# A recommender kernel: the cast of the weight chunks from the twelfth on moves from ScalarE to GpSimd

### What does this kernel compute?

```python
X = X_sparse + offsets
fm1 = jnp.sum(fm1_emb[X], axis=1) + bias + X_dense @ fm1_dense_W.T + fm1_dense_b
A = jnp.transpose(emb_tables[:, X, :], (1, 0, 2, 3))
P = A * jnp.swapaxes(A, 1, 2)
fm2 = jnp.einsum('bijd,ij->b', P, mask)[:, None]        # mask: upper triangle
dnn = A.reshape(A.shape[0], DNN_IN)                     # DNN_IN = 10816
dnn = dnn + jax.nn.relu(X_dense @ dense_W.T + dense_b)
h = jax.nn.relu(_bn(dnn @ W1.T + b1, g1, beta1))        # W1: 256 x 10816
h = jax.nn.relu(_bn(h @ W2.T + b2, g2, beta2))
return jax.nn.sigmoid(fm1 + fm2 + h @ Wout.T + bout)
```

### Which lines change?

The casts of chunks 12 to 42 leave ScalarE's loop. GpSimd does them, ahead of a field's first gather or between its fourth and fifth, where `pool_chunks` lists them, from an assumed place of each field in the loop's steps. VectorE's `wlo` of these chunks waits for GpSimd's semaphore. For chunk 12 the list gives field 9, between the gathers; for chunk 13 field 10, between the gathers; for chunk 14 field 11, ahead of them; for chunk 15 field 11, between them.

```diff
+POOL_FROM = 12
...
+def pool_chunks(f, half):
+
+    def at(f, half):
+        return 6.5 * (f - 3) - 3 + 2.7 * half
+    here, there = at(f, half), at(f, half + 1) if half == 0 else at(f + 1, 0)
+    return [c for c in range(POOL_FROM, NCH) if here <= 2 * KPC * c - W_AHEAD - 0.5 < there]
...
+            def make_whi(c):
+
+                pool.wait_ge(w_in[c % NWRAW], 16 * (c // NWRAW + 1))
+                pool.wait_ge(mm_done, chunk_users(c - NW)[-1] + 1)
+                nc.gpsimd.tensor_copy(whi[:, c % NW, :], wraw[:, c % NWRAW, :]).then_inc(whi_pool, 1)
...
+                for c in pool_chunks(f, 0):
+                    make_whi(c)
+                if f >= F:
+                    for c in pool_chunks(f, 1):
+                        make_whi(c)
                 if f < F:
...
                     for t in range(NBT):
+                        if t == HALF:
+                            for c in pool_chunks(f, 1):
+                                make_whi(c)
                         nc.gpsimd.indirect_dma_start(
...
-                while chunk < NCH and 0 < chunk and max(0, 2 * KPC * chunk - W_AHEAD) <= s:
+                while chunk < POOL_FROM and 0 < chunk and max(0, 2 * KPC * chunk - W_AHEAD) <= s:
                     make_whi(chunk)
                     chunk += 1
...
-                dve.wait_ge(whi_done, c + 1)
+                if c < POOL_FROM:
+                    dve.wait_ge(whi_done, c + 1)
+                else:
+                    dve.wait_ge(whi_pool, c - POOL_FROM + 1)
                 nc.vector.tensor_tensor(wlo[:, c % NW, :], wraw[:, c % NWRAW, :],
                                         whi[:, c % NW, :].bitcast(f32), ALU.subtract).then_inc(wlo_done, 1)
```

More of the change, by code:

```diff
@@ L280, in recommender @@
             sem(n) for n in ("d_done", "relu_done", "t_done", "hi_done", "lo_done", "mm_done"))
+        whi_pool = sem("whi_pool")
         whi_done, wlo_done = sem("whi_done"), sem("wlo_done")
```

### What does the profiler show before the change?

The page is one execution under the profiler, slowest core; times in us unless marked ns, Lnnn a source line. Parts: engine busy times, 40 slices in busy tenths (PEclk is TensorE's granted clock), DMA queues, the critical chain, the costliest instruction groups (busy, mean ns, idle before and its releaser), DMA issues.

```text
span 348.9 us, 7020 instructions
## 1 busy us (share of the span) xinstructions
PE 340.9 (98%) x2160; PEld 281.6 (81%) x2160; DVE 234.4 (67%) x885; ACT 265.2 (76%) x528; POOL 212.0 (61%) x245
## 2 busy tenths in 40 slices
PE   6999999999999999999999999999999999999996
PEld 4778888788888887888888888878888888888775
DVE  4646566666655555665566776777878788778584
ACT  6677878988788788887788777777877777777744
POOL 6777777777777777757556677377776763000100
PEclk9999999999999999999999999999999999999999
DMA  5767777788876767667647667467676879100000
GB/s 155 196 199 214 212 223 218 227 257 288 225 217 200 226 194 203 194 195 205 193 130 208 180 186 221 139 187 215 195 198 178 199 183 160 36 2 2 0 2 0
DMA packets 22411, 59.84 MB, mean 172 GB/s; under 512 B 4936, under 2 KB 5320, under 8 KB 22376
## 3 DMA queue, kind: packets, MB, share of 16 engines
q0 software_dynamic: 13312, 44.42, 47.2%
q1 hardware_dynamic: 8920, 14.98, 13.8%
q10 hardware_dynamic: 144, 0.01, 0.0%
HBM read 58.69 MB, written 0.70 MB: 170 GB/s over the span
## 4 chain that ended last, share of the span: by engine, by line
PE 87%; POOL 3%; ACT 3%; issue 2%; DMA 2%; DVE 2%; DVEq 0%; ACTq 0%
PE acc L852 62%; PE xps L828 12%; PE xps L806 11%; POOL gath L407 3%; DMA gath<-table,idx 1%; ACT xps L505 1%; ACT xhi L516 1%; PE xps L915 1%; DMA kept<-xs 1%; PE acc L948 1%; DVE stats L764 0%; ACT whi L426 0%; ACT kept L441 0%; PE acc L783 0%; DVE xlo L684 0%
## 5 line engine op out<-in xcount | busy, mean ns | idle before, releaser
L407 POOL DMA_INDIRECT gath<-table,idx x208 | 202.5, 973 | 67.5 <-issue 58.3
L684 DVE TENSOR_TENSOR xlo<-xps,xhi 128x512 fp32r<-128x512 f32 x167 | 115.3, 691 | 100.2 <-ACT xhi L516 98.7
L852 PE MATMUL acc<-xhi,whi 128*128 128x512 f32 x334 | 145.3, 435 | 0.9 <-DVE xlo L684 0.9
L505 ACT ACTIVATE xps<-xps 128x512 f32<-128x512 f32 x170 | 99.4, 586 | 57.2 <-PE xps L806 56.4
L852 PE MATMUL acc<-xlo,whi 128*128 128x512 f32 x334 | 131.2, 393 | 0.0
L852 PE MATMUL acc<-xhi,wlo 128*128 128x512 f32 x334 | 131.2, 393 | 0.0
L516 ACT CAST xhi<-xps 128x512 fp32r<-128x512 f32 x167 | 98.9, 593 | 12.9 <-PE xps L828 12.7
L828 PEld LDWEIGHTS xps<-identr,gathr 128*128 128x128 f32 x624 | 81.4, 141 | 23.6 <-ACT xps L505 3.2
L806 PE MATMUL xps<-xd,dense 126*128 126x256 bf16 x340 | 90.5, 287 | 0.0
L828 PE MATMUL xps<-identr,gathr 128*128 128x128 f32 x624 | 83.8, 246 | 1.2 <-DMA gath<-table,idx 0.6
L852 PEld LDWEIGHTS acc<-xhi,wlo 128*128 128x128 f32 x334 | 62.7, 188 | 14.3
(11 more groups left out here) (82 smaller groups left out, 125.4 us busy)
## 6 DMA issues: line engine op xcount, KB each, us to landing
wraw<-w1t SPq DMA_DIRECT2D x43, 256.0 KB, 3.4
gath<-table,idx POOLq DMA_INDIRECT x208, 3.7
dense<-parts SPq DMA_DIRECT2D x24, 84.0 KB
parts<-dense SPq DMA_DIRECT2D x3, 227.7 KB, 3.5
dense<-d SPq DMA_DIRECT2D x1, 227.9 KB, 4.0
dense<-d SPq DMA_DIRECT2D x1, 227.5 KB, 3.5
kept<-small SPq DMA_DIRECT2D x1, 196.0 KB, 2.5
w<-w2t SPq DMA_DIRECT2D x1, 128.0 KB, 4.7
```

Source lines behind the costliest of these rows:

```text
L407: nc.gpsimd.indirect_dma_start(gath[:, f % NA, t, :], None, table, bass.IndirectOffsetOnAxis(ap=idx[:, f, t:t + 1], axis=0)).then_inc(gath ...
L505: nc.scalar.activation(xps[u % NPS][:], xps[u % NPS][:], ACT.Relu).then_inc(relu_done, 1)
L684: nc.vector.tensor_tensor(x_at(xlo, late_lo, u), xps[u % NPS][:], x_at(xhi, late_hi, u).bitcast(f32), ALU.subtract).then_inc(lo_done, 1)
L852: ins = nc.tensor.matmul(acc[t][g][:], weights, moving, start=(kt == 0 and term == 0), stop=(kt == NKT - 1 and term == 2))
```

### How fast was the old version?

| what | before |
|---|---|
| median of 3 runs | 350.41 us (350.30 to 350.61) |
| profiled execution, its own time | 350.66 us |
| span of its trace | 348.9 us |
| TensorE busy | 340.9 us (98% of the span) |
| ScalarE busy | 265.2 us (76%) |
| VectorE busy | 234.4 us (67%) |
| GpSimd busy | 212.0 us (61%) |
| `whi` casts on ScalarE | 43, 26.9 us in all |
| gathers issued by GpSimd | 208, 202.5 us in all |

### What did the forecast say?

The prediction took TensorE to bound the stretch from 100 to 330 us. It added a 3.3 us stall from chunk 13's late cast and took off 0.4 us of ScalarE relief: 350.4 + 3.3 - 0.4 = 353.3 us, range 351.4 to 355.4.

### Faster or slower?

Change in run time: +1.6%.

The changed kernel takes 355.90 us (median of 5 runs, 355.63 to 356.37), against 350.41 us before: a ratio of 1.0158, 95% interval 1.0144 to 1.0172. It is 5.5 us slower. The time lies above the predicted range of 351.4 to 355.4 us.

What follows compares the result with a forecast made beforehand.

Steps and rivals of the forecast that it cites:

- What bounds the stretch: From 100 to 330 us TensorE is busy 229.57 of 230 us, so a stall is never earned back.
- Which cast is late: Chunk 13's cast, behind field 10's fourth gather, is done near 114.1 us; VectorE wants it at 108.7.
- How the lateness reaches TensorE: VectorE's wlo, a product and unit 51's xlo end at about 115.7 us; TensorE, due at 112.37, stalls 3.3 us.
- That later chunks have margin: Chunk 14 lands near 120.3 us against 121.7, chunk 15 near 126.3 against 129.3; the margin mostly grows.
- the deadline: When chunk 14's cast is due: 121.7 us, already moved by the stall at chunk 13.
- The relief of ScalarE: 31 casts fewer on ScalarE return at most TensorE's idle time from 100 to 330 us, about 0.4 us.
- Casts that slow VectorE: Slow side: casts of 1 us, or blocking VectorE's two-operand work, add 1 to 2 us through chunks 13, 14, 22.

### Why the prediction missed the size of the loss

The forecast was 353.3 us, with a range of 351.4 to 355.4; the kernel took 355.9. The main cause of the 5.5 us is one late cast on GpSimd, that of weight chunk 13, which stops TensorE for 4.47 us and lets its clock fall for the step behind. With only this cast on GpSimd the kernel took 356.6 us. With all 31 casts on GpSimd, but those of chunks 13, 14 and 15 half a field earlier, it took 350.4 us, against 350.5 before.

- **What bounds the stretch: right.** The forecast took TensorE as busy without a gap, so that a stop is not earned back. The second unit behind the stop was 5.47 us late, and the span grew by 5.2 us.
- **Which cast is late: right.** GpSimd gets to chunk 13 behind its gathers, and the forecast said that its cast ends near 114.1 us; it ended at 113.27. The cast took 0.63 us against an estimate of 0.7.
- **How the lateness reaches TensorE: this step failed.** The forecast followed VectorE alone: `wlo` (the rest of the weight chunk), a product, then the `xlo` of unit 51, and a stop of 3.3 us there. But ScalarE works in order too. Its copies into `kept` wait (through `prod_done`) for the product behind the late `wlo`, and the relu of unit 53 stands behind these copies. TensorE wants that relu just ahead of the `xlo`, and it came later: it ended at 115.96 us, the `xlo` at 114.79. The stop was 4.47 us. With the copies put behind the relu, and VectorE's wait for the cast as long as ever (4.99 us), the stop was 2.71 us at the very place that the forecast named, and the kernel took 353.4 us. So the path that was priced at 3.3 us is worth 2.7, and the one that was left out adds 1.8.
- **The clock: this term was left out of the sum.** After the stop, the granted clock was 0.50, 1.2 GHz, for about 3 us, and one step took 3.22 us instead of 1.89. With filler matmuls through the stop, the clock stayed at 2.4 GHz and the kernel took 354.5 us, 1.4 less. The Trainium skill, "TensorE: Matmul & The Clock Gate", section "What's actually happening", says that the throttled clock is the default and that activity releases it; the window rows here agree, with 1.00 before the stop, 0.76 in its last microsecond and 0.50 behind it.
- **That later chunks have margin: failed, and the stop hid it.** Chunk 14 was in time only since TensorE had been delayed first. With chunk 13 alone cast earlier, TensorE stood for 2.85 us behind chunk 14, and the kernel took 354.3 us. The forecast had chunk 14 due at 118.4 us without the stop; its cast ended at 119.60 there, 1.2 us after that, and the stop of 2.85 us came through ScalarE's copies again, which the deadline left out. Nor did the margin grow from there on: with chunks 13 to 15 in time, chunk 18 was 1.3 us late and stopped TensorE for 0.68 us.
- **The relief of ScalarE: forecast at 0.4 us at most, about 0.7 in the traces.** The bound was TensorE's idle time between 100 and 330 us, 0.43 us. But the steps behind unit 52 took 214.72 us in the changed kernel against 215.38 before, and against 215.39 with chunk 13 alone on GpSimd. Of the four long steps that are gone (0.7 us over 1.89 each, together), only one has an idle row, of 0.17 us. In the kernel with chunks 13 to 15 cast earlier the relief was spent on the late chunk 18 (0.9 us), so its time is that of before within 0.1%.
- **Casts that slow VectorE: named as a risk; no cost shows.** VectorE was busy for 243.9 us instead of 234.4 in the kernel with chunks 13 to 15 cast earlier, whose time is that of before.

Worked out from the traces, from start to start of TensorE's matmuls, the sum is 4.63 (stop) + 1.33 (clock) - 0.66 (relief) = 5.3 us. The medians differ by 5.5 us. The two spans differ by 5.2, as the changed kernel's trace was 0.49 us ahead at unit 50 (the other had waited 0.64 us for a gather near 23 us) and lost 0.42 us in its last 16 matmuls. So the two terms that the forecast lacked, 1.8 us of ScalarE's copies and 1.3 us of the clock, are what carried the time out of its range.

### What carries over to other kernels?

When an operation moves to another engine's instruction stream, compare the time at which that stream gets there with the time at which the consumer wants it, chunk by chunk, and then follow the lateness through every in-order engine that waits for anything behind the consumer; the first of these to block the bounding engine sets the price. A fixed schedule of steps is only as good as the pace it assumes: here GpSimd came about 5 us late to one cast, in the stretch where it had not yet caught up with its gathers. Removing the worst late item exposes the next one, so the test of the cure is the whole list. And don't take the idle time of the bounding engine for the most that relief can bring: here it was 0.43 us, and 0.66 came back. Compare the lengths of its steps, from start to start, instead.

### What did the runs show of the hardware?

A stop of TensorE can cost more than its length. After 4.47 us of idle time the granted clock was 0.50 and the next step took 1.3 us more. After 2.85 us (chunk 13 alone moved) the traced execution, 354.24 us, shows 0.50 as well, and another of the same kernel took 352.83 us at a mean clock of 0.999. After 2.71 us (the copies moved) the trace shows 1.00; one of the four executions took 2.2 us more than the others, at a mean clock of 0.990, and without a trace it stays open whether the clock fell there.

Some of VectorE's products get longer with the casts on GpSimd. Minimum, median and maximum of the products with 208 columns, in ns, before and then after:

```profile
L662 DVE CUSTOM_DVE_ANT_1 product<-gath,kept x104: 359/368/420, 175.3 to 323.1; 128x208 f32<-128x208 f32 x104
```

```profile
L686 DVE CUSTOM_DVE_ANT_1 product<-gath,kept x104: 357/368/1165, 180.3 to 327.9; 128x208 f32<-128x208 f32 x104
```

The median is the same and the longest is three times as long. One of the long ones, in the changed kernel, and the cast beside it:

```profile
197.87 1.17 DVE L686 CUSTOM_DVE_ANT_1 product<-gath,kept 128x208 f32<-128x208 f32 x1
...
198.17 0.62 POOL L389 CAST whi<-wraw 128x512 fp32r<-128x512 f32 x1
```

The casts themselves ranged from 604 to 1017 ns. The Trainium skill, "SBUF — State Buffer", section "SBUF: two separate sides", describes the port pair that VectorE and GpSimd share as a lock that one instruction holds for its whole length while the other blocks. The pair above fits that in its length: the product's 1.17 us are its usual 0.37, the 0.62 of the cast and 0.18 more. It doesn't show who held the ports, as the product's record begins 0.30 us ahead of the cast's and the cast took no longer than usual (median 0.62); no run here isolated it.
